# Two attention layers: scores and contexts as 64x64 fp32 tiles, scores one pair late, contexts between the outputs

## The chip, the cores and the metric

The kernel runs on one core of one Trainium2 chip. Its time is the device time of the whole program in microseconds (us), one launch. TensorE multiplies matrices (PE in the rows; PEld is its loading of weights), VectorE (DVE), ScalarE (ACT) and GpSimd (POOL) work element by element, SyncE (SP) issues most transfers. TensorE writes to PSUM, eight banks of 128 partitions by 512 fp32.

## The reference

16 sequences of 64 tokens and 256 features pass through two blocks. Each block is a gated attention over a latent context, then a gated mixture of experts (the experts are not touched by the change). Cut to the attention of layer 0 (layer 1 has no rotary tables):

```python
q_big = rope(einsum('bshk,hkq->bshq', (hidden_q @ Wq.T), w_kc_q))      # 16 heads, 192 wide
q_r   = einsum('bshq,hqr->bhsr', q_big, W_qr)
k_r   = einsum('bld,hdr->bhlr', kv_r, W_kr)                            # context: 64 tokens, 64 wide
attn  = softmax(einsum('bhsr,bhlr->bhsl', q_r, k_r), axis=-1)
ctx_c = einsum('bhsl,bld->bhsd', attn, kv_r)
out   = einsum('bhsd,hkd->bhsk', ctx_c, w_kc_kv) ... @ Wo.T
x     = x + tanh(gate) * out
```

## The kernel before

The 1024 tokens are 8 tiles of 128 (two sequences, or batches, each). The 16 heads are 8 pairs, and each layer loops over the pairs. Every engine has its own program, written by hand; each executes its instructions in order and waits on semaphores. So the order of lines within an engine's `body` is the order of work.

The weights are folded first, so that a pair's query for the scores is a 128 x 1024 matrix `G`: rows 0 to 63 are the first head's query in the space of the context, rows 64 to 127 the second's. In layer 0 TensorE computes rotary latents (`query_latents`, L626: six groups `(h, j)`, half of the tokens `h` and chunk `j`, six products of 512 columns each). VectorE multiplies each group by the tables (`rope(i, n)`, L1245: two instructions, or four for the shared chunk `j = 2`). TensorE then multiplies with `Wp` (L673) in two halves of the tokens, and ScalarE copies the result to `G`. In layer 1 `G` comes straight from `queries` (L704).

Large products that need precision go as three single-pass products ("fp32r"): both operands are split into an upper part, copied by ScalarE, and the rest, which VectorE forms by subtraction ("lower"). Other products are fp32; the trace records each of those (except transposes) twice.

Scores (L563): the keys lie block-diagonally in `kbd`, so that for one batch one product of a 128x64 stationary part of `G` with 128 columns gives both heads' scores. Bank 6 holds tiles 0 to 3, bank 7 tiles 4 to 7, and each half has a signal of its own. VectorE takes the maximum and subtracts it (`softmax_shift`, L1206), ScalarE takes the exponential, VectorE the sums and reciprocals (`softmax_sums`, L1217), GpSimd multiplies (L473; VectorE does it for the last pair). TensorE transposes the tiles (L574), ScalarE copies the transposed probabilities to `PT`, VectorE forms their lower part (`transposed_lower`, L1188). In layer 0 the scores of a pair are TensorE's last work in its body, and the transposes come in the next body behind the latents; in layer 1 the transposes come behind `t1` and `out_weights`, then `m` (both prepare the next pair's weights), then the scores.

Behind the loop (`context_and_output`, L589) the contexts of all 16 batches are computed (three single-pass products with the block-diagonal values `vbd` each; six batches have seven of their eight pairs done while the last softmax runs). ScalarE and VectorE split them into `PT`, and then eight outputs of 24 products follow, each added to the stream by VectorE (`add_output`, L1230), which goes on to the next layer norm.

Expert weights are loaded into the places of `vbd` and `PT`; `room_for` (L309) holds SyncE back until these are free.

## Time and profile before

| | us |
|---|---|
| runs (median of 3) | 560.87 (559.91 to 2458.62) |
| profiled execution | 564.37 |
| its span, first to last instruction | 562.5 |
| busy in the span: PE, PEld, DVE | 457.0, 367.6, 369.1 |
| busy in the span: ACT, POOL | 171.5, 136.8 |
| mean granted TensorE clock | 0.895 |

The terms of a sum are read from the profiled execution and belong to its 564.37; what lies around the span is 1.87. Layer 0's last normalisation starts at 183.23 and the next stage's transposes at 213.71; in layer 1 the same two are at 402.69 and 433.30. In a row of the timeline the time is a start from the span's beginning, followed by how long the instruction (or `xN` of them) took; what stands in brackets is the engine's idle time before it and what ended that.

### The profile page before, as it was taken

The page shows a single profiled execution, that of the slowest core. Times are in us where ns is not written, and L with a number is a line of the kernel's source. Part 1 is how long each engine was busy: PE and PEld are TensorE (multiplying, and loading weights), DVE is VectorE, ACT ScalarE, POOL GpSimd, SP SyncE. Part 2 cuts the span into 40 slices and gives each one's busy share as a digit, 9 for nine tenths or more (in the row PEclk, how much of TensorE's full clock was granted, in tenths as well). Part 3 has the DMA queues.
Part 4 walks back from the last instruction along what each step waited for, and adds up shares of the span by engine and source line. Part 5 has one row for each costly group of instructions (what it writes and reads, how often), then busy time and mean ns, then how long its engine had stood idle before and what let it go on. Part 6 is the DMA issues. An engine that isn't in the chain of part 4 may idle for free.

```text
span 562.5 us, 8968 instructions
## 1 busy us (share of the span) xinstructions
PE 457.0 (81%) x2894; PEld 367.6 (65%) x2894; DVE 369.1 (66%) x969; ACT 171.5 (30%) x412; POOL 136.8 (24%) x146
## 2 busy tenths in 40 slices
PE   4599999999999997366994479999899755999900
PEld 4368667766766897245873368888799643788800
DVE  5988889888988854733554647668865574455632
ACT  2234232232213602012540135565531101455400
POOL 4815101100110000064406302221100007452073
PEclk9889999999999999567998579999999669799955
DMA  7302211220122061023535204420057103467243
GB/s 258 120 1 75 76 32 44 75 75 3 71 73 73 1 238 62 2 85 94 151 104 163 65 2 144 129 93 19 2 188 298 37 2 102 108 155 134 85 114 110
DMA packets 27424, 51.48 MB, mean 92 GB/s; under 512 B 5184, under 2 KB 16832, under 8 KB 27392
## 3 DMA queue, kind: packets, MB, share of 16 engines
q1 hardware_dynamic: 23264, 39.79, 20.8%
q0 software_dynamic: 4128, 11.28, 8.7%
q8 instruction: 19, 0.31, 0.2%
q14 instruction: 13, 0.11, 0.1%
HBM read 40.83 MB, written 10.22 MB: 91 GB/s over the span
## 4 chain that ended last, share of the span: by engine, by line
PE 58%; issue 16%; DVE 12%; POOL 8%; DMA 3%; another core or an unknown queue 1%; ACT 1%; POOLq 0%; SPq 0%; DVEq 0%
PE ps L861 10%; PE ps L673 8%; PE ps L521 7%; PE ps L523 7%; PE ps L522 7%; POOL qc L502 5%; PE ps L886 4%; POOL probs L473 2%; PE ps L569 2%; PE ps L827 2%; PE ps L621 2%; PE ps L542 2%; PE ps L579 1%; PE ps L871 1%; DMA W<-attn 1%
## 5 line engine op out<-in xcount | busy, mean ns | idle before, releaser
L486 POOL DMA_INDIRECT qb<-stream_rows,gather_rows x54 | 51.5, 953 | 175.5 <-DVE gather_rows L1393 141.1
L473 POOL TENSOR_TENSOR probs<-probs,rowrec 128x512 f32<-128x512 f32 x28 | 28.6, 1043 | 165.4 <-DVE rowrec L1224 165.4
L861 PE MATMUL ps<-experts_s,ring 128*128 x216 | 61.2, 409 | 5.9 <-issue 5.4
L1186 DVE TENSOR_TENSOR big<-ps,big 128x512 fp32r<-128x512 f32 (+3 forms) x80 | 46.6, 629 | 20.9 <-ACT big L932 20.7
L932 ACT ACTIVATE big<-ps 128x512 fp32r<-128x512 f32 (+3 forms) x80 | 41.1, 564 | 59.3 <-PE ps L579 53.9
L1435 DVE SCALAR_TENSOR_TENSOR silu<-silu,ps 128x128 f32<-128x128 f32 x62 | 17.7, 286 | 60.4 <-ACT silu L1083 34.8
L521 PE MATMUL ps<-xs_hi,A_hi 128*128 128x512 f32 x128 | 53.4, 417 | 4.4 <-DVE xs_lo L1181 4.4
L521 PE MATMUL ps<-big 128*128 128x256 f32 (+3 forms) x172 | 52.3, 304 | 0.0
L523 PE MATMUL ps<-big 128*128 128x256 f32 (+3 forms) x172 | 51.7, 301 | 0.0
L522 PE MATMUL ps<-big 128*128 128x256 f32 (+3 forms) x172 | 51.7, 301 | 0.0
L522 PE MATMUL ps<-xs_lo,A_hi 128*128 128x512 f32 x128 | 51.5, 402 | 0.0
L523 PE MATMUL ps<-xs_hi,A_lo 128*128 128x512 f32 x128 | 51.5, 402 | 0.0
L861 PEld LDWEIGHTS ps<-experts_s,ring 128*128 128x128 f32 x216 | 39.9, 206 | 10.7 <-issue 6.9
L932 ACT ACTIVATE ring<-ps 128x128 f32<-128x128 f32 (+1 forms) x116 | 32.8, 326 | 38.5 <-PE ps L827 20.7
L502 POOL DMA_INDIRECT qc<-expert_rows,slot_i x32 | 30.3, 948 | 52.2 <-DMA expert_rows<-G 43.0
L542 PE MATMUL ps<-ident,qb 128*128 128x128 f32 x64 | 13.8, 377 | 26.9 <-DVE qb L1173 25.4
L886 PE MATMUL ps<-experts_s,ring 128*128 x108 | 33.8, 398 | 1.0 <-issue 1.0
L521 PEld LDWEIGHTS ps<-big 128*128 128x128 f32 x172 | 32.9, 191 | 1.7 <-DVE big L1186 0.4
L1212 DVE TENSOR_REDUCE rowmax<-ps 128x8 f32<-128x512 f32 x32 | 21.8, 683 | 18.4 <-PE ps L569 18.4
L938 ACT ACTIVATE qb<-X,shift,rstd 128x256 f32<-128x256 f32 x16 | 8.7, 593 | 82.0 <-DVE shift L1169 64.4
L523 PEld LDWEIGHTS ps<-big 128*128 128x128 f32 x172 | 32.9, 191 | 1.0
L522 PEld LDWEIGHTS ps<-big 128*128 128x128 f32 x172 | 32.9, 191 | 0.9
(140 smaller groups left out, 934.1 us busy)
## 6 DMA issues: line engine op xcount, KB each, us to landing
experts_s<-ffn SPq DMA_DIRECT2D x24, 384.0 KB, 5.5
expert_rows<-G SPq DMA_DIRECT2D x54, 128.0 KB
W<-attn SPq DMA_DIRECT2D x8, 704.0 KB, 4.1
W<-attn SPq DMA_DIRECT2D x8, 672.0 KB, 4.2
W<-attn SPq DMA_DIRECT2D x16, 320.0 KB, 4.3
stream_rows<-qb SPq DMA_DIRECT2D x16, 128.0 KB, 1.8
X<-x SPq DMA_DIRECT2D x4, 256.0 KB, 5.3
out<-X SPq DMA_DIRECT2D x8, 128.0 KB
```

Of the source, the lines that this page charges most:

```text
L473: nc.gpsimd.tensor_tensor(part, part, rowrec[:, 4 * h:4 * h + 4, :].unsqueeze(3).to_broadcast([P, 4, 2, L]), ALU.mult).then_inc(s.p, 1)
L486: nc.gpsimd.indirect_dma_start(XG[:, u, :], None, rows_d[n], bass.IndirectOffsetOnAxis(gather_rows[:, b:b + 1], 0)).then_inc(xg_landed[u], 16)
L502: nc.gpsimd.indirect_dma_start(CG[:, use % CG_RING, :], None, hidden_d[n], bass.IndirectOffsetOnAxis(slot_i[:, t, k:k + 1].bitcast(U32), 0 ...
L521: nc.tensor.matmul(dst, lhs[0], rhs[0], start=start, stop=False)
L522: nc.tensor.matmul(dst, lhs[0], rhs[1], start=False, stop=False)
L523: return nc.tensor.matmul(dst, lhs[1], rhs[0], start=False, stop=stop)
L542: last = nc.tensor.transpose(psum[banks[b]][:, (2 * c + k) * P:(2 * c + k + 1) * P], xn[:, t, c * P:(c + 1) * P], ident[:])
L673: last = nc.tensor.matmul(psum[4 + h][a * DC:(a + 1) * DC, :], Wp[:, k, a * DC:(a + 1) * DC], rows[:, a, h * HALF:(h + 1) * HALF], start=( ...
L861: last = nc.tensor.matmul(psum[GU_BANK + u][:, 0:GU], rows[c], cols[c], start=(c == 0), stop=(c == NCH - 1))
L886: nc.tensor.matmul(psum[OUT_BANK + i % 2][:, 0:DM], ring[i % 2][:, DM:], cols, start=True, stop=True).then_inc(s.d.sem, 1)
L932: return nc.scalar.activation(dst, src, ACT.Copy)
L1186: V.tensor_tensor(dst, src, upper.bitcast(F32), ALU.subtract).then_inc(done, 1)
```

## The change

The scores become, for each batch and each head, a product of a 64x64 part of `G` with the 64 columns of a plain `keys`. Head `k` goes to bank `6 + k`; in odd batches the row halves are swapped (`a = k ^ b`), so that in a bank each half of the partitions is written from one row half of the array. One signal follows all 32 products. The softmax steps run over heads `k` instead of halves of the tiles. The transposes wait for both multiplications.

In layer 0 the scores of pair `i - 1` move into body `i`, behind the second group of latents; transposes go between the two halves of the products with `Wp`. VectorE's order becomes rope 0 and 1, maximum and subtraction, rope 2 to 4, sums, rope 5.

Probabilities are no longer split: `PT` is fp32, `transposed_lower` goes, and a context is, for each batch and head, one fp32 product of 64x64 values with up to 512 columns. The contexts go to `CT`, a ring of three tiles, in six banks; three tiles are computed ahead, and the others each between two outputs, which use banks 6 and 7 in turn. VectorE's lowering of the contexts moves into `add_output`. The block-diagonal operands, their zeroing and their copies go. Expert weights of both layers now start at the place of `xs`, `A` and `PT`, and `room_for` waits for the last queries instead of the contexts.

```diff
-            end = EXPERT0[n] + (e + 1) * PACKF
-            if e < E1:
-                engine.wait_ge(at[n].c, NB)
-                if end > PT0:
-                    engine.wait_ge(at[n].o, (end - PT0 - 1) // (2 * TOK) + 1)
+            if e == E1:
+                return
+            queried = at[0].q if n == 0 else at[1].g
+            engine.wait_ge(queried, (6, 2)[n] * HP)
+            end = (e + 1) * PACKF
+            if end > PT0:
+                engine.wait_ge(at[n].c, 2 * ((end - PT0 - 1) // TILE + 1))
...
+            def scores(s):
+                for t in range(NT):
+                    for b in range(2):
+                        tok = t * P + b * S
+                        for k in range(2):
+                            a = slice((k ^ b) * DC, ((k ^ b) + 1) * DC)
+                            last = nc.tensor.matmul(psum[6 + k][b * S:(b + 1) * S, t * L:(t + 1) * L],
+                                                    G[a, tok:tok + S], keys[a, 2 * t + b, :],
+                                                    start=True, stop=True)
+                last.then_inc(s.s, 1)
+            def transposes(s, i, banks, halfway=None):
+                pe.wait_ge(s.p, 2 * i + 2)
                 for h in range(2):
-                    pe.wait_ge(s.g_ev, 2 * i + h + 1)
-                    for t in range(4):
-                        for b in range(2):
-                            tok = (4 * h + t) * P + b * S
-                            last = nc.tensor.matmul(psum[6 + h][b * S:(b + 1) * S, t * P:(t + 1) * P],
-                                                    G[:, tok:tok + S], kbd[:, 2 * (4 * h + t) + b, :],
-                                                    start=True, stop=True)
-                    last.then_inc(s.s, 1)
-            def transposes(s, i, banks):
-                for h in range(2):
-                    pe.wait_ge(s.p, 2 * i + h + 1)
+                    if h and halfway:
+                        halfway()
                     for t in range(4):
                         last = nc.tensor.transpose(psum[banks[h]][:, t * P:(t + 1) * P],
                                                    probs[:, 4 * h + t].rearrange("p a l -> p (a l)"), ident[:])
                     last.then_inc(s.t, 1)
-            def context(b, pairs):
+            def context(t, pairs):
                 cols = slice(pairs.start * S, pairs.stop * S)
-                return product(psum[b % 8][:, cols], cut(vbd, slice(None), b),
-                               [PT[:, b // 2, a, pairs, b % 2 * S:(b % 2 + 1) * S] for a in range(2)])
-            def context_and_output(s, n):
-                early = 6
-                pe.wait_ge(kv_ready, 4)
+                for b in range(2):
+                    bank = psum[(2 * t + b) % (2 * CT_RING)]
+                    for k in range(2):
+                        rows, a = slice(k * L, (k + 1) * L), slice((k ^ b) * DC, ((k ^ b) + 1) * DC)
+                        last = nc.tensor.matmul(bank[a, cols], values[rows, 2 * t + b, :],
+                                                PT[rows, t, pairs, b * S:(b + 1) * S], start=True, stop=True)
+                return last
+            def output(s, t):
+                pe.wait_ge(s.c_ev, 2 * t + 2)
+                if t >= 2:
+                    pe.wait_ge(s.x, t - 1)
+                for p in range(HP):
+                    last = product(psum[6 + t % 2][:, 0:DM], [CT[:, t % CT_RING, a, p, :] for a in range(2)],
+                                   cut(N, slice(None), p), start=(p == 0), stop=(p == HP - 1))
+                last.then_inc(s.o, 1)
+            def context_and_output(s, n, before_scores=None):
+                pe.wait_ge(context_step, ROWS_READY)
                 pe.wait_ge(s.t_ev, 2 * HP - 2)
                 pe.wait_ge(s.n_ev, HP)
-                for b in range(early):
-                    context(b, slice(0, HP - 1))
+                context(0, slice(0, HP - 1))
+                if n == 1:
+                    pe.wait_ge(s.g_ev, 2 * HP)
+                    scores(s)
+                for t in range(1, CT_RING):
+                    context(t, slice(0, HP - 1))
                 transposes(s, HP - 1, (6, 7))
                 pe.wait_ge(s.t_ev, 2 * HP - 1)
-                for b in range(NB):
-                    if b == 6:
-                        pe.wait_ge(s.t_ev, 2 * HP)
-                    if b >= 8:
-                        pe.wait_ge(s.c_ev, b - 7)
-                    context(b, slice(HP - 1, HP) if b < early else slice(0, HP)).then_inc(s.c, 1)
+                for t in range(CT_RING):
+                    context(t, slice(HP - 1, HP)).then_inc(s.c, 2)
+                pe.wait_ge(s.t_ev, 2 * HP)
                 for t in range(NT):
                     if t == NT - 1:
                         transpose_tiles(n, 0, (0, 1))
-                    pe.wait_ge(s.c_ev, max(2 * t + 2, t + 9))
-                    for p in range(HP):
-                        last = product(psum[t][:, 0:DM], [PT[:, t, a, p, :] for a in range(2)],
-                                       cut(N, slice(None), p), start=(p == 0), stop=(p == HP - 1))
-                    last.then_inc(s.o, 1)
+                    output(s, t)
+                    if t + CT_RING < NT:
+                        pe.wait_ge(s.c_ev, 2 * t + 2)
+                        context(t + CT_RING, slice(0, HP)).then_inc(s.c, 2)
...
                         pe.wait_ge(s.a_ev, 2 * i + 2)
                         pe.wait_ge(s.wp_ev, i)
+                        query_latents(0, (0,))
+                        pe.wait_ge(s.g_ev, 2 * i)
+                        query_latents(0, (1,))
+                        scores(s)
                         pe.wait_ge(s.n_ev, i)
-                        query_latents(0)
-                        pe.wait_ge(s.g_ev, 2 * i)
+                        query_latents(0, (2,))
                     query_latents(1)
-                    if not first:
-                        transposes(s, i - 1, (6, 7))
...
                     for h in range(2):
+                        if h and not first:
+                            transposes(s, i - 1, (6, 7))
...
                     if first:
-                        pe.wait_ge(kbd_ready, 1)
-                    else:
-                        pe.wait_ge(s.t_ev, 2 * i)
-                    scores(s, i)
+                        pe.wait_ge(keys_ready, 1)
...
-                        transposes(s, i - 1, (0, 1))
+                        transposes(s, i - 1, (0, 1), lambda: pe.wait_ge(s.g_ev, 2 * i + 2))
                     if not final:
+                        if first:
+                            pe.wait_ge(s.g_ev, 2)
                         pe.wait_ge(s.t1_ev, i + 2)
                         m(W[1 - u], 3)
-                    scores(s, i)
+                    scores(s)
...
-                    act.wait_ge(s.c, b + 1)
-                    copy(PT[:, b // 2, 0, :, b % 2 * S:(b % 2 + 1) * S],
-                         psum[b % 8][:].rearrange("p (h s) -> p h s", h=HP)).then_inc(s.c_hi, 1)
+                    act.wait_ge(s.c, 2 * (b // 2) + 2)
+                    if b >= 2 * CT_RING:
+                        act.wait_ge(s.o, b // 2 - CT_RING + 1)
+                    copy(CT[:, b // 2 % CT_RING, 0, :, b % 2 * S:(b % 2 + 1) * S],
+                         psum[b % (2 * CT_RING)][:].rearrange("p (h s) -> p h s", h=HP)).then_inc(s.c_hi, 1)
...
-            def transposed_lower(s, i, banks):
-                for h in range(2):
-                    dve.wait_ge(s.t_hi, 2 * i + h + 1)
-                    hi, lo = (PT[:, 4 * h:4 * h + 4, a, bass.ds(i, 1), :].rearrange("p t a k -> p t (a k)")
-                              for a in range(2))
-                    lower(lo, psum[banks[h]][:].rearrange("p (t k) -> p t k", k=P), hi, s.t_ev)
...
-            def context_lower(s):
-                for b in range(NB):
+            def context_lower(s, t):
+                for b in (2 * t, 2 * t + 1):
                     dve.wait_ge(s.c_hi, b + 1)
-                    hi, lo = (PT[:, b // 2, a, :, b % 2 * S:(b % 2 + 1) * S] for a in range(2))
-                    lower(lo, psum[b % 8][:].rearrange("p (h s) -> p h s", h=HP), hi, s.c_ev)
+                    hi, lo = (CT[:, t % CT_RING, a, :, b % 2 * S:(b % 2 + 1) * S] for a in range(2))
+                    lower(lo, psum[b % (2 * CT_RING)][:].rearrange("p (h s) -> p h s", h=HP), hi, s.c_ev)
...
             def softmax_shift(s, i):
-                for h in range(2):
-                    dve.wait_ge(s.s, 2 * i + h + 1)
-                    sc = psum[6 + h][:].rearrange("p (t a l) -> p t a l", t=4, a=2)
-                    mx = rowmax[:, 4 * h:4 * h + 4, :]
+                dve.wait_ge(s.s, i + 1)
+                for k in range(2):
+                    sc = psum[6 + k][:].rearrange("p (t l) -> p t l", t=NT)
+                    mx = rowmax[:, :, k]
...
+                V.scalar_tensor_tensor(X[:, t, :], psum[6 + t % 2][:, 0:DM], tgate[:, g:g + 1], X[:, t, :],
                                        ALU.mult, ALU.add).then_inc(s.x, 1)
+                if t + CT_RING < NT:
+                    context_lower(s, t + CT_RING)
...
                     if not first:
+                        rope(i, 0)
+                        rope(i, 1)
                         softmax_shift(s, i - 1)
-                        rope(i, 0)
-                        softmax_sums(s, i - 1)
-                        rope(i, 1)
-                    rope(i, 2)
-                    for n in range(3, 6):
+                    for n in range(2, 5):
                         rope(i, n)
                     if not first:
-                        transposed_lower(s, i - 1, (6, 7))
+                        softmax_sums(s, i - 1)
+                    rope(i, 5)
```

## Rows read from the trace of the kernel before

**Rows 1.** Timeline, layer 0, one pair: start us, us, engine, line, operation [idle before]

```profile
101.72 0.69 DVE L1212 TENSOR_REDUCE rowmax<-ps 128x8 f32<-128x512 f32 x1 [2.02 <-PE ps L569]
...
102.52 0.50 PE L521 MATMUL ps<-xs_hi,A_hi 128*128 128x512 f32 x1
...
103.79 0.40 PE L523 MATMUL ps<-xs_hi,A_lo 128*128 128x512 f32 x1
...
116.40 1.29 DVE L1186 TENSOR_TENSOR big<-ps,big 128x512 f32 x2
...
117.31 1.03 PE L673 MATMUL ps<-qc,Wp 128*64 128x512 f32 x4
...
119.89 1.85 PE L569 MATMUL ps<-kbd,G 128*64 128x128 f32 x30
...
120.98 0.69 DVE L1212 TENSOR_REDUCE rowmax<-ps 128x8 f32<-128x512 f32 x1 [2.03 <-PE ps L569]
```

**Rows 2.** Stretches: us, busy (count) of PE, PEld, DVE, ACT, POOL, PEclk, DMA, GB/s

```profile
24.60:31.40 6.80, 5.05 (x17) 4.07 (x18) 6.16 (x11) 4.28 (x6) 5.91 (x6) 0.50 0.00 1
...
102.50:121.70 19.20, 19.13 (x120) 13.31 (x118) 16.89 (x29) 5.30 (x10) 2.05 (x2) 1.00 0.16 55
...
437.60:441.00 3.40, 1.13 (x11) 1.03 (x10) 2.95 (x19) 0.09 (x1) 0.00 (x0) 1.00 0.00 0
...
441.00:444.40 3.40, 2.46 (x11) 2.02 (x11) 1.74 (x15) 2.19 (x4) 0.00 (x0) 0.50 0.46 154
```

**Rows 3.** Chain that ended last, in order of time: start us, us, what

```profile
42.81 1.79 PE ps L569 x32
...
367.74 0.79 POOL probs L473
...
376.33 0.79 POOL probs L473
```

**Rows 4.** Timeline, stage behind layer 0, columns as in rows 1

```profile
178.07 0.69 DVE L1212 TENSOR_REDUCE rowmax<-ps 128x8 f32<-128x512 f32 x1 [2.32 <-PE ps L569]
...
183.23 0.69 DVE L1227 TENSOR_TENSOR probs<-probs,rowrec 128x512 f32<-128x512 f32 x1
...
183.98 0.66 PE L579 MATMUL ps<-ident,probs 128*128 128x128 f32 x4 [0.76 <-DVE probs L1227]
...
184.67 9.69 ACT L932 ACTIVATE big<-ps 128x512 fp32r<-128x512 f32 x17 [0.81 <-PE ps L579]
...
185.30 10.25 DVE L1186 TENSOR_TENSOR big<-ps,big 128x512 fp32r<-128x512 f32 x17 [0.72 <-ACT big L932]
...
193.55 0.28 PE L521 MATMUL ps<-big 128*128 128x256 f32 x1
...
213.71 1.03 PE L542 MATMUL ps<-ident,qb 128*128 128x128 f32 x8
```

**Rows 5.** Groups by shape (busy us, mean ns, idle); two timeline rows

```profile
L673 PE MATMUL ps<-qc,Wp 128*64 128x512 f32 x64 | 16.9, 604 | 0.4
...
119.03 0.15 PEld L673 LDWEIGHTS ps<-qb,Wp 128*64 128x64 f32 x2 [0.28 <-issue]
...
450.62 0.36 PE L806 MATMUL ps<-mask,ones 128*128 128x16 f16 x8
```

**Rows 6.** Timeline, layer 1, one pair, columns as in rows 1

```profile
367.74 2.04 POOL L473 TENSOR_TENSOR probs<-probs,rowrec 128x512 f32<-128x512 f32 x2 [6.55 <-DVE rowrec L1224]
...
369.51 1.09 PE L579 MATMUL ps<-ident,probs 128*128 128x128 f32 x8
...
370.44 1.00 PE L766 MATMUL ps<-T,W 128*128 128x64 f32 x8
...
371.37 1.97 PE L569 MATMUL ps<-kbd,G 128*64 128x128 f32 x32
...
372.69 0.68 DVE L1212 TENSOR_REDUCE rowmax<-ps 128x8 f32<-128x512 f32 x1
```

**Rows 7.** Page, part 2: GB/s moved, in 40 equal slices

```profile
GB/s 258 120 1 75 76 32 44 75 75 3 71 73 73 1 238 62 2 85 94 151 104 163 65 2 144 129 93 19 2 188 298 37 2 102 108 155 134 85 114 110
```

More of the change, by code:

```diff
@@ L75, in build @@
         X = sb("X", [P, NT, DM])
+        with nc.sbuf_tensor("experts_s", [P, PT0 + NT * TILE], F32) as experts_s:
+            pass
         xs = split("xs", [P, NCH, TOK])
+        A = split("A", [P, NCH, 2 * DQ])
+        PT = sb("PT", [P, NT, HP, P])
+        CT = sb("CT", [P, CT_RING, 2, HP, P], F32R)
+        N = split("N", [P, HP, DM])
         ident = sb("ident", [P, P])
-        kbd = sb("kbd", [P, NB, 2 * L])
-        with nc.sbuf_tensor("experts_s", [P, N0 + 2 * HP * DM], F32) as experts_s:
-            pass
-        big = sb("big", [P, N0 + 2 * HP * DM], F32R)
-        vbd = [big[:, a * VBD:(a + 1) * VBD].rearrange("p (b d) -> p b d", b=NB) for a in range(2)]
-        PT = big[:, PT0:N0].rearrange("p (t a h k) -> p t a h k", t=NT, a=2, h=HP)
-        N = [big[:, N0 + a * HP * DM:N0 + (a + 1) * HP * DM].rearrange("p (h d) -> p h d", h=HP) for a in range(2)]
+        keys = sb("keys", [P, NB, L])
+        values = sb("values", [P, NB, DC])
         W = [sb(f"W{u}", [P, max(PACK0, PACK1)]) for u in range(2)]
-        WF = [sb(f"WF{u}", [P, PACKF]) for u in range(2)]
+        shared_s = sb("shared_s", [P, PACKF])
         stats = sb("stats", [P, NT, 6])
@@ L140, in build @@
         kvT_s, kvTrot_s = probs[:].rearrange("p t a l -> p (t a) l"), G[:].rearrange("p (b l) -> p b l", b=NB)
-        kv_s = [WF[u][:, 0:HALF].rearrange("p (b l) -> p b l", b=NB // 2) for u in range(2)]
+        kv_s = [values[:, u * NB // 2:(u + 1) * NB // 2] for u in range(2)]
         rope_s = [kvTrot_s[:, u * NB // 2:(u + 1) * NB // 2] for u in range(2)]
@@ L419, in _ @@
         def _(pool):
-            nc.gpsimd.memset(kbd[:], 0.0).then_inc(zeros_ready, 1)
-            for part in vbd:
-                nc.gpsimd.memset(part.bitcast(F32), 0.0).then_inc(zeros_ready, 1)
             nc.gpsimd.memset(ones16[:], 1.0).then_inc(zeros_ready, 1)
@@ L952, in whole_tiles, with exps @@
                     copy(xnT[:, :, tk], psum[banks[b]][:].rearrange("p (c k) -> p c k", c=NCH)).then_inc(ln[n].whole.sem, 1)
-            def exps(s, i, h):
-                act.wait_ge(s.sub, 2 * i + h + 1)
-                part = probs[:, 4 * h:4 * h + 4]
+            def exps(s, i, k):
+                act.wait_ge(s.sub, 2 * i + k + 1)
+                part = probs[:, :, k, :]
                 nc.scalar.activation(part, part, ACT.Exp).then_inc(s.exp, 1)
@@ L1006, in body @@
                     queries(s, i)
-                def context_rows_upper():
-                    for half, cols in ((slice(0, L), slice(0, DC)), (slice(L, P), slice(DC, 2 * DC))):
-                        for u in range(2):
-                            last = copy(vbd[0][half, u * NB // 2:(u + 1) * NB // 2, cols], kv_s[u][half])
-                    last.then_inc(vbd_hi, 1)
                 normalise(0, 0)
@@ L1215, in softmax_shift @@
                                     ALU.subtract).then_inc(s.sub, 1)
             def softmax_sums(s, i, normalise=False):
-                for h in range(2):
-                    part, rec = probs[:, 4 * h:4 * h + 4], rowrec[:, 4 * h:4 * h + 4, :]
-                    dve.wait_ge(s.exp, 2 * i + h + 1)
-                    V.tensor_reduce(rowsum[:, 4 * h:4 * h + 4, :], part, AX, ALU.add).then_inc(s.sum, 1)
-                    dve.wait_ge(s.sum, 2 * i + h + 1)
-                    V.reciprocal(rec, rowsum[:, 4 * h:4 * h + 4, :]).then_inc(s.rec, 1)
+                for k in range(2):
+                    part, rec = probs[:, :, k, :], rowrec[:, :, k]
+                    dve.wait_ge(s.exp, 2 * i + k + 1)
+                    V.tensor_reduce(rowsum[:, :, k], part, AX, ALU.add).then_inc(s.sum, 1)
+                    dve.wait_ge(s.sum, 2 * i + k + 1)
+                    V.reciprocal(rec, rowsum[:, :, k]).then_inc(s.rec, 1)
@@ L1291, in attention0 @@
                 softmax_sums(s, HP - 1, normalise=True)
-                transposed_lower(s, HP - 1, (6, 7))
-                context_lower(s)
+                for t in range(CT_RING):
+                    context_lower(s, t)
             def m_lower(i, bank=3):
@@ L1318, in attention1 @@
                 softmax_sums(s, HP - 1, normalise=True)
-                transposed_lower(s, HP - 1, (6, 7))
-                context_lower(s)
+                for t in range(CT_RING):
+                    context_lower(s, t)
             route_step, route_steps = sem("route_step"), [0]
```

70 lines of the change are left out of this document (24 added, 46 removed).

## The prediction

> **What bounds the kernel now.** I read the page's slices of the span first (for what the transfers do), then the stretches by engine, the chain that ended last, and the order of time inside one repetition of each attention loop and of the stage after it. The change touches two attention layers (8 pairs of heads each) and the "context and output" stage behind each; the expert stages keep their work.
>
> In layer 0 a pair takes 19.26 us, from one maximum (L1212) to the next [rows 1], and TensorE is busy in practically all of it, 19.13 of 19.20, VectorE in 16.89 [rows 2]. VectorE is nearly as tight: from the first maximum (101.72) to the end of the last rotary product (116.40, where the next instruction starts) it runs without a break for 14.68 us [rows 1]. The second half of the products with `Wp` (L673), which needs that last rotary product, starts only at 117.31 [rows 1]. So today TensorE is late there by 0.91, and VectorE has that much to spare.
>
> In layer 1 a pair takes 8.59 us (GpSimd's multiplication, 367.74 to 376.33) [rows 3], and it is a chain: maximum, exponential, sums, GpSimd's multiplication, transposes, `m`, scores, maximum. TensorE fills its waits with work of the next pair.
>
> Behind each loop, from the end of the last normalisation (183.23 + 0.69 = 183.92) to the transposes of the next stage at 213.71, there are 29.79 us [rows 4]; there TensorE is the bound again: the last outputs start at 193.55 and seven of them fill the time to 213.71, 2.88 each [rows 4].
>
> **The change part by part.**
>
> *Scores.* 16 fp32 products of 128x64 by 128 columns become 32 of 64x64 by 64 columns. An fp32 product leaves two records (32 now per pair); 64 in the new form. Two column tiles run side by side now: one L673 record lasts 604 ns on the mean [rows 5], yet 12 follow one another in 119.89 - 117.31 = 2.58 us, 0.215 each [rows 1]. The columns are as many in all (64 x 64 = 32 x 128); if the two row halves run side by side as the two column halves do, four records are at work and not two: half of today's 1.75 to 1.79, 0.87 us [rows 1, 3]. No row shows row halves at work together or records following so closely, so the bounds are 0.87 (array) and, by eight small products that took 0.36 us, 0.045 a record, 2.9 us [rows 5]. I take 0.87 to 1.0: the paired weight loads, 64 columns each, are both over within 0.15 us [rows 5], so issue is not at its limit now.
>
> The Trainium skill, TensorE: Matmul & The Clock Gate, section "Wait — 56ns, not 53.3ns?", says that matmuls do not start closer together than about 25 ns however few their columns. By that rule 64 records take 1.6 us and scores gain almost nothing; the sum by it is that of the second rival below. No row here tests it with tiles.
>
> *Scores one pair late, layer 0.* The scores leave the end of the body and go behind two of the next body's latents. Count from P, the end of the second half of the products. The first latents take, from first start to last end, 103.79 + 0.40 - 102.52 = 1.67 [rows 1]; with 0.15 for the change of tile and 0.06 for the semaphore (183.92 to 183.98 [rows 4]) rope 0 starts at P + 1.88. The second latents need 1.40 (six steps of 0.233), rope 0 only about 1.19, so VectorE waits 0.21. Then it runs the same instructions as now without a break: rope 1, the maximum and subtraction, ropes 2 to 4, sums, rope 5. The scores are there in time: P + 0.15 + 2.80, and 1.09 to 1.25 from their start to the maximum (119.89 to 120.98 [rows 1]), so P + 4.2, when VectorE gets there at 4.47. So the next second half starts at 1.88 + 0.21 + 14.68 + 0.06 = 16.83 and ends 2.58 later: **19.41 a pair, 0.15 more than now, seven times: +1.1.** TensorE has 0.9 less to do in that time, but the loop is now VectorE's chain plus one group of latents, where before it was that chain plus half the scores (1.09) with TensorE late. The removed lowering of the transposes (1.29 per pair, `x2` at 116.40 [rows 1]) goes from the place behind the chain, where VectorE now waits anyway, and so gives nothing. GpSimd's two multiplications (2.04 [rows 6]) end about 1.5 after the sums, while rope 5 needs 2.8: hidden; without that cover transposes would hold back the products.
>
> *Layer 1.* The transposes now wait for both multiplications, and one signal follows all the scores. From the maximum at 372.69 - 8.59 = 364.10 to the end of GpSimd's second, 369.78: 5.68. Semaphore 0.06, eight transposes 0.93 (369.51 to 370.44), `m` 0.93 (to 371.37) [rows 6], scores 1.09 to 1.32 to the maximum (from 119.89 to 120.98 [rows 1], or 371.37 to 372.69 [rows 6]); I take 1.25. That is 8.85, **+0.26 a pair, seven times: +1.8.** That a pair's first four transposes used to run under the second multiplication, and now don't, costs what the shorter scores give. The lowering here was off the path too.
>
> *Contexts and outputs.* A batch's context was three single-pass products of 512 columns; a tile's is now four fp32 products of 64x64 by 512 (8 records). At four side by side a tile needs a quarter of 8 times 0.43 (an L673 record's share of two: 2 x 0.215 [rows 1]), 0.86, with a change of tile 1.0; if rows do not overlap, 1.7. From the end of the normalisation M: transposes of both halves; then on ScalarE two copies of them and two of contexts, 0.57 each (9.69 / 17), and on VectorE two lowerings, 0.60 each (10.25 / 17) [rows 4], in a row with waits between; the first output starts at about M + 3.9. Seven outputs (20.16) and five contexts between them (5.0) give M + 29.1, where before it was 29.79: **-0.7 per layer.** In the ring, `output(t+3)` waits for a lowering issued behind `add_output(t)`, 3.9 us a tile against some 2.1 on VectorE: hidden, also under the rstd chain. In layer 0 the last scores now come after one context and the eviction of `G`, P + 1.0 instead of P, and both banks must be full before the maximum: M, which comes 5.85 after the maximum's start (178.07 to 183.92 [rows 4]), is 1.2 later, at P + 8.15. **Layer 0 +0.5, layer 1 -0.7.**
>
> *What stands still.* Three tiles' contexts are done early as before, now 0.75 each (0.86 x 448 / 512). So TensorE has nothing from about P + 3.6 (scores until 2.0, two contexts) to P + 8.2 in layer 0 (4.6 us), and in layer 1, where three contexts lie in that gap, some 3.6 us; then again about 1.6 before the first output. A stretch of 3.40 us with 1.13 busy was followed by a granted clock of 0.50 (1.2 instead of 2.4 GHz), and another fall lasted 6.80 us [rows 2]. At half clock transposes (0.93) and the last contexts (0.4) double, and outputs lose about 0.8: 2.1 per layer. Bounds: 0 if the clock holds, 3.8 if it stays down 3.4 longer. **+4.2.**
>
> *No cost.* The zeroing of the block-diagonal operands, their copies and GpSimd's lowering go: the first scores followed the products on the chain that ended last [rows 3], so they hid under those. Experts may load earlier: their transfers ran in the slices around 408 to 436 us (188 and 298 GB/s [rows 7]) and are first read about 30 us after; earlier buys nothing, and their buffers hold no live data by then.
>
> **Sum:** 1.1 + 1.8 + 0.5 - 0.7 + 4.2 = +6.9. The profiled execution took 564.37 (span 562.50), so 571.3 by its time; the median of the runs shown is 560.87, 3.5 lower, so **567.8** as forecast.
>
> **The rivals.**
>
> *TensorE was the bound, and its saving arrives.* For it: 19.13 of 19.20 busy [rows 2]. If VectorE's chain is shorter than I put it (its instructions have new shapes), layer 0 gives 0.87 a pair, -6.1 for seven; with the clock held as well: 560.87 - 6.1 + 1.8 + 0.5 - 0.7 = 556.4. Against it: 14.68 without a break, and the latents now inside the loop. 18 in 100.
>
> *Slower: issue sets the scores.* Place: the 64 records. If they take 1.79 as now, the maximum in layer 0 waits 4.2 + 0.92 - 4.47 = 0.65 a pair (+4.6), in layer 1 0.92 a pair (+6.4), 0.9 more at the last pair: +11.9, 579.7; at 2.9 us some 595. It decides from scores of about 1.1 us on. For it: 64 instead of 32 records and no row with closer starts; against it: two loads within 0.15 [rows 5]. 20 in 100.
>
> *Row halves do not run together.* Then scores stay at 1.79 and each of five contexts in two layers costs 0.85 more: +11.9 + 8.5, 588.2. The trace has column halves at work together only. Of it the Trainium skill, TensorEngine Tiling (Array Packing), section "Key Properties", says that tiles load weights and multiply independently, four of 64x64. 8 in 100.
>
> **How the numbers follow.** My case: 47 in 100; its own range is 563 (clock holds) to 572 (stays down longer). Faster in a way I don't see, under 550: 7. The range 553 to 582 leaves out the rows that don't overlap, the unseen gains and the upper end of the issue case: about 19 in 100. About 2% (11.2 us) is what a measurement of this kernel can tell from no change; below 549.7 is faster, above 572.1 slower. Faster 0.08; slower: 17 of the issue case, the 8, and 2 of mine, 0.27; same 0.65.
>
> **What would show it.** Layer 0: maximum to maximum 19.4, with VectorE unbroken from rope 1 to rope 5 and TensorE waiting for it at L673's second half; 18.4 would be the first rival. Scores: 64 records in about 0.9 us, or 1.6 and more. Layer 1: 8.85 between GpSimd's multiplications. Behind the loops: a granted clock of 0.50 for some us, and 29 us from M to the next stage's transposes plus that loss. A clock at 1.00 there, or context groups of 1.7, proves those terms wrong.

## The result, and the profile after

| | before | changed |
|---|---|---|
| median, us | 560.87 | 567.73 (564.73 to 569.51) |
| ratio | | 1.0133, 95% interval 1.0100 to 1.0166 |
| profiled execution; its span | 564.37; 562.5 | 564.73; 562.9 |
| mean granted clock in the profile | 0.895 | 0.880 |

The changed kernel is 1.3% slower. A second pair, run side by side, gave 569.2 against 561.59 (ratio 1.0125, 1.0093 to 1.0158). The profiled execution of the changed kernel was its fastest; that of before was slower than all its other runs but the one of 2458.62, which is in no ratio here. So the two spans differ by only 0.4 us. For the comparison of stages a second profile of each is used below (spans 563.8 and 559.6).

Layer 0, one pair of the changed kernel, columns as in [rows 1]; then the same stretch and one pair of layer 1, columns as in [rows 2]:

```profile
114.64 0.65 PE L677 MATMUL ps<-qc,Wp 128*64 128x512 f32 x2
...
117.36 0.50 PE L505 MATMUL ps<-xs_hi,A_hi 128*128 128x512 f32 x1
...
119.07 0.69 DVE L1240 TENSOR_TENSOR qc<-ps,cosQ_s 128x512 f32<-128x512 f32 x1 [3.10 <-PE ps L507]
...
120.35 1.16 PE L554 MATMUL ps<-keys,G 64*64 64x64 f32 x64
...
121.66 0.68 DVE L1199 TENSOR_REDUCE rowmax<-ps 128x8 f32<-128x512 f32 x1
...
127.73 0.68 DVE L1240 TENSOR_TENSOR qs<-ps,sinQ_s 128x512 f32<-128x512 f32 x1
...
128.46 0.74 PEld L534 LDWEIGHTS ps<-W 128*128 128x128 f32 x6 [0.28 <-DVE qs L1240]
...
132.78 1.09 PE L566 MATMUL ps<-ident,probs 128*128 128x128 f32 x8
...
133.22 0.69 DVE L1240 TENSOR_TENSOR qb<-ps,sinQ_s 64x512 f32<-64x512 f32 x1
...
133.96 0.14 PEld L677 LDWEIGHTS ps<-qc,Wp 128*64 128x64 f32 x2 [0.33 <-DVE qb L1240]
133.96 0.65 PE L677 MATMUL ps<-qc,Wp 128*64 128x512 f32 x2
```

```profile
114.64:133.96 19.32, 19.16 (x150) 12.34 (x150) 15.84 (x28) 5.29 (x11) 2.06 (x2) 1.00 0.16 54
...
340.61:349.45 8.84, 7.80 (x110) 6.63 (x110) 5.07 (x11) 4.63 (x11) 2.05 (x2) 1.00 0.39 117
```

From one second half of the products with `Wp` to the next (114.64 to 133.96) there are 19.32 us; the mean over six pairs is 19.30 (before 19.25). The scores' 64 records take 1.16 us from first start to last end. TensorE is still busy in 19.16 of 19.32, as it was before [rows 2]. But a busy row covers short waits, and the weight loads (PEld) show two, both for VectorE: the second group of weights starts at 128.46, just behind rope 3 (127.73 + 0.68), and the second half of the products at 133.96, just behind rope 5 (133.22 + 0.69). In the kernel before, neither place waits for VectorE. In layer 1 a pair has gone from 8.59 to 8.84, and TensorE's busy time there leaves a full microsecond open.

Timeline of layer 1, one pair; it answers to [rows 6]:

```profile
340.61 2.05 POOL L458 TENSOR_TENSOR probs<-probs,rowrec 128x512 f32<-128x512 f32 x2 [22.78 <-DVE rowrec L1211]
...
342.71 1.09 PE L566 MATMUL ps<-ident,probs 128*128 128x128 f32 x8 [1.04 <-POOL probs L458]
...
343.64 1.00 PE L768 MATMUL ps<-T,W 128*128 128x64 f32 x8
...
344.58 1.16 PE L554 MATMUL ps<-keys,G 64*64 64x64 f32 x64
...
345.80 0.69 DVE L1199 TENSOR_REDUCE rowmax<-ps 128x8 f32<-128x512 f32 x1 [0.28 <-PE ps L554]
```

The chain can be read in one go: TensorE waits 1.04 for GpSimd, then transposes, `m` and scores follow one another, then the maximum.

Timeline behind layer 0 (it answers to [rows 4]), and three stretches by engine: the fall of the clock, and from the last normalisation to the next stage's transposes in both layers; last, for comparison, the first part of that stage in the kernel before:

```profile
183.16 1.97 PE L566 MATMUL ps<-ident,probs 128*128 128x128 f32 x8 [4.47 <-DVE probs L1214]
...
187.71 0.55 PE L505 MATMUL ps<-N_hi,CT 128*128 128x256 f32 x1 [1.74 <-DVE CT L1180]
...
192.95 1.09 PE L577 MATMUL ps<-PT,values 64*64 64x512 f32 x8
...
193.97 0.38 PE L505 MATMUL ps<-N_hi,CT 128*128 128x256 f32 x1
```

```profile
182.50:192.70 10.20, 7.80 (x55) 7.32 (x56) 4.28 (x7) 4.13 (x8) 0.00 (x0) 0.50 0.53 197
183.10:216.20 33.10, 31.30 (x241) 26.09 (x242) 17.90 (x48) 10.64 (x20) 0.00 (x0) 0.85 0.20 70
403.90:435.80 31.90, 30.10 (x241) 24.89 (x242) 17.91 (x48) 10.64 (x20) 0.00 (x0) 0.89 0.39 129
```

```profile
183.90:193.50 9.60, 9.52 (x52) 8.15 (x53) 8.88 (x16) 8.42 (x16) 0.00 (x0) 1.00 0.01 2
```

TensorE stands still for 4.47 us, and the granted clock then is 0.50 for 10.2 us, where before it stayed at 1.00. Eight transposes take 1.97 and not 1.09, the first output 5.24 (187.71 to 192.95). The stage is 33.1 us long and not 29.8; in layer 1 31.9.

### The profile page after: what moved, and what is told of

Its sections match the earlier page's. It is cut to its first block, busy times and chain, and to the rows that moved or that the text cites. A ratio compares the mean times of both kernels' runs of the same rounds, so it can differ in the third digit from the quotient of the medians.

```text
span 562.9 us, 9995 instructions
## 1 busy us (share of the span) xinstructions
PE 447.3 (79%) x3450; PEld 342.8 (61%) x3450; DVE 348.7 (62%) x935; ACT 167.2 (30%) x407; POOL 126.8 (23%) x139
## 4 chain that ended last, share of the span: by engine, by line
PE 44%; DVE 24%; issue 19%; POOL 6%; DMA 4%; ACT 1%; another core or an unknown queue 1%; POOLq 0%; SPq 0%; DVEq 0%
PE ps L862 10%; PE ps L505 5%; PE ps L507 4%; PE ps L506 4%; PE ps L677 4%; PE ps L887 4%; DVE qb L1240 4%; POOL qc L487 4%; PE ps L829 2%; DVE qc L1240 2%; POOL probs L458 2%; DVE rowmax L1199 2%; DVE qs L1240 2%; PE ps L577 2%; DVE rowsum L1209 2%
## 5 line engine op out<-in xcount | busy, mean ns | idle before, releaser
L933 ACT ACTIVATE ring<-ps 128x128 f32<-128x128 f32 (+1 forms) x116 | 33.1, 325 | 36.9 <-PE ps L829 21.6
L505 PE MATMUL ps<-N_hi,CT 128*128 128x256 f32 x128 | 39.3, 307 | 3.5 <-DVE CT L1180 3.5
L506 PE MATMUL ps<-N_lo,CT 128*128 128x256 f32 x128 | 37.8, 295 | 0.0
L507 PE MATMUL ps<-N_hi,CT 128*128 128x256 f32 x128 | 37.7, 294 | 0.0
L959 ACT ACTIVATE probs<-probs 128x512 f32<-128x512 f32 x32 | 20.2, 632 | 55.2 <-DVE probs L1201 55.2
L1240 DVE TENSOR_TENSOR qc<-ps,cosQ_s 128x512 f32<-128x512 f32 x32 | 22.0, 688 | 23.4 <-PE ps L507 22.6
L505 PEld LDWEIGHTS ps<-xs_hi,A_hi 128*128 128x128 f32 x128 | 24.6, 192 | 17.5 <-DVE xs_lo L1175 6.9
L505 PEld LDWEIGHTS ps<-N_hi,CT 128*128 128x128 f32 x128 | 26.2, 205 | 11.9 <-issue 11.9
L1077 ACT ACTIVATE silu<-ps 128x128 f32<-128x128 f32 x62 | 17.2, 278 | 49.1 <-PE ps L862 40.1
L566 PE MATMUL ps<-ident,probs 128*128 128x128 f32 x128 | 18.9, 294 | 16.2 <-DVE probs L1214 8.2
L566 PEld LDWEIGHTS ps<-ident,probs 128*128 128x128 f32 x128 | 14.8, 148 | 26.6 <-POOL probs L458 16.8
L1180 DVE TENSOR_TENSOR CT<-ps,CT 128x512 fp32r<-128x512 f32 x32 | 20.2, 683 | 15.5 <-ACT CT L933 15.5
## 6 DMA issues: line engine op xcount, KB each, us to landing
expert_rows<-G SPq DMA_DIRECT2D x54, 128.0 KB
stream_rows<-qb SPq DMA_DIRECT2D x16, 128.0 KB, 1.8
out<-X SPq DMA_DIRECT2D x8, 128.0 KB
```

The source lines that it names most:

```text
L505: nc.tensor.matmul(dst, lhs[0], rhs[0], start=start, stop=False)
L506: nc.tensor.matmul(dst, lhs[0], rhs[1], start=False, stop=False)
L507: return nc.tensor.matmul(dst, lhs[1], rhs[0], start=False, stop=stop)
L566: last = nc.tensor.transpose(psum[banks[h]][:, t * P:(t + 1) * P], probs[:, 4 * h + t].rearrange("p a l -> p (a l)"), ident[:])
L933: return nc.scalar.activation(dst, src, ACT.Copy)
L1240: return V.tensor_tensor(dst.rearrange("p (b s) -> p b s", s=S), psum[n][half, :].rearrange("p (b s) -> p b s", s=S), tbl[half, j, :].unsq ...
```

## The experiments

Each of these is the changed kernel with one edit, unless it is said otherwise; `...` marks where an edit is cut. The medians stand against 569.2 for the changed kernel, measured with the first four of them, and 561.2 to 561.6 for the one before, measured beside each.

**The changed kernel again.**

> The changed kernel once more, as the base for the others of this call: about 567 us. Theory A (the start became cheaper, because the zeroing went): the first second half of the products with Wp of layer 0 again starts some 2.5 us earlier than in the first trace of before. Theory B (two executions of one program differ by that much): it starts 1 to 3 us away from where it started in the first trace of the change. The periods should repeat to 0.05 us: 19.31 in layer 0, 8.85 in layer 1.

Measured: 569.2. Periods 19.30 and 8.85. The last of the first pair's products, which the loops' edits don't touch, starts at 37.7 us here and at 39.7 in the first trace; over ten profiles of kernels with the same start it lies between 37.7 and 41.8, and with it goes how long the clock stands at 0.5 near 22 us (3.4 in the earliest, 10.2 in the latest two, 6.8 in most). The two traces of before give 41.1 and 42.2. So most of the 2.5 us by which the first trace of the change was ahead there is spread between executions (theory B); whether the removed zeroing gave one microsecond of it stays open.

**The clock held behind the loops.**

```
+                for _ in range(5 if n == 1 else 4):
+                    context(2, slice(0, HP - 1))
                 transposes(s, HP - 1, (6, 7))
...
                 pe.wait_ge(s.t_ev, 2 * HP)
+                bridge(7, 7)
```

> The changed kernel with work that changes nothing in the two places behind each loop where TensorE stands still: the third tile's contexts are computed again (5 times in layer 0, 4 in layer 1), and 7 identity products go to a free bank before the first output. Theory (the fall of the granted clock to 0.5 is what the gap costs): the clock stays at 1.00 there, the transposes take 1.09 and not 1.97 us, the first output 2.9 and not 5.2; from the end of the last normalisation to the next stage's transposes about 30 us and not 33.2 and 32.0; 3.3 and 1.8 us gained, about 562.5 in all. Rival (the longer stage comes from the outputs and contexts themselves, not from the clock): the stage stays above 31.5 us in both layers and the time at 567.

Measured: 563.86, 5.3 less. The same two stretches by engine, and the first transposes and output of layer 0:

```profile
184.30:214.40 30.10, 29.74 (x255) 24.53 (x256) 17.90 (x48) 10.62 (x20) 0.00 (x0) 1.00 0.22 81
404.40:434.50 30.10, 29.71 (x254) 24.50 (x255) 17.93 (x48) 10.62 (x20) 0.00 (x0) 1.00 0.42 136
```

```profile
184.36 1.09 PE L566 MATMUL ps<-ident,probs 128*128 128x128 f32 x8 [0.71 <-DVE probs L1217]
185.70 0.58 PE L577 MATMUL ps<-PT,values 64*64 64x64 f32 x24 [0.25 <-ACT PT L936]
```

The clock stays at 1.00, the transposes take 1.09, both stages 30.1. 3.0 and 1.8 us come back in the profile: the gap's price, as the theory has it. What is left, 30.1 against 29.8 before, belongs to contexts and outputs.

**`m` ahead of the transposes, layer 1.**

```
-                    if not first:
-                        transposes(s, i - 1, (0, 1), ...)
                     if not final:
                         pe.wait_ge(s.t1_ev, i + 2)
                         m(W[1 - u], 3)
+                    if not first:
+                        transposes(s, i - 1, (0, 1), ...)
                     scores(s)
```

> The changed kernel with m moved ahead of the transposes in layer 1, into the 1.04 us in which TensorE waits for GpSimd, and ScalarE's copy of M ahead of its copies of the transposes. Theory (layer 1 is the chain maximum, sums, GpSimd, transposes, m, scores, maximum): m leaves the chain, 8.85 becomes 7.9 to 8.1, seven times, about 561.5 in all. Rival (TensorE or the making of M is the bound behind the chain): the period stays above 8.5 us, because the queries then wait for M or TensorE is late for the transposes; 565 or more.

Measured: 565.04 (552.23 to 566.74; the 552.23 stands alone, and no profile shows it). The period is 8.02:

```profile
353.97 1.10 PE L768 MATMUL ps<-T,W 128*128 128x64 f32 x8
355.06 1.09 PE L566 MATMUL ps<-ident,probs 128*128 128x128 f32 x8
356.08 1.16 PE L554 MATMUL ps<-keys,G 64*64 64x64 f32 x64
```

`m` now runs where TensorE waited, and the scores follow the transposes at once. 0.83 a pair, 5.0 us in six periods: the period does what the theory says, and the chain is confirmed. The time falls by 4.2 and misses the 561.5 of the theory: the stage behind takes 33.1 and not 31.9 (the fall of the clock lasts longer), which takes 1.2 back.

**Scores in their own pair again, layer 0.** The scores return to the end of their pair's body, transposes and softmax steps to the places that they had before.

```
-                        query_latents(0, (1,))
-                        scores(s)
...
                         last.then_inc(s.g, 1)
+                    scores(s, second_half)
```

> The changed kernel with one part undone: in layer 0 the scores of a pair are again the last work of its own body, the transposes stand between the latents and the next weights, and the softmax steps come first in VectorE's order; tiles, PT, contexts and ring stay as changed. Theory 1, the prediction's (the period is VectorE's 14.68 us plus what is between the products and its first instruction): with scores of 1.1 us ready 1.3 after the products, 1.4 + 14.7 + 2.6 gives 18.7 a pair and not 19.31, and the last normalisation 1 us earlier; about 562.5. Theory 2 (TensorE is full, and what tile changes cost is what the scores save): the undone order has two tile changes fewer (products in one piece, latents in one piece), and TensorE's own sum is 18.6 to 18.8, so the same gain with VectorE waiting. Rival (scores one pair late is what carries the change): 19.3 or more, at or above 567.

Measured: 568.12, period 19.45. Both theories wanted 18.7, and both miss. The maximum now waits for the second eviction of `G` and for all 32 products. It starts 1.74 behind the products (118.17 to 119.91), where in before the first half of the tiles was enough (1.09 after the products [rows 1]); rope 3 is then late for TensorE (its next weights wait until 111.28 for a rope whose second part starts at 110.54). With a head in each bank there is no half to begin with. The run is not the old order alone: the scores are split, and between their halves a small product waits for the eviction, so they take 1.77 from their start to the next work (118.17 to 119.94) and not 1.09. So it shows that the old order, done this way, costs 0.15 a pair more than the new one, not that late scores carry the change; in the whole, 568.12 against 569.2, it is no slower.

**Latents early, layer 0.**

```
                     for h in range(2):
                         if h and not first:
                             transposes(s, i - 1, (6, 7))
+                        if h and not final:
+                            pe.wait_ge(s.a_ev, 2 * i + 4)
+                            query_latents(0, (0,))
```

> The changed kernel with the first group of the next pair's latents computed ahead of the second half of the products with Wp in layer 0 (the lower parts of the next weights then come ahead of rope 5). VectorE no longer waits for products and latents (4.5 us) between two pairs; TensorE's work is the same, in one more piece. Theory 1, the prediction's (VectorE's chain plus one group of latents sets the period): 19.31 falls to about 18.5, about 563 in all. Theory 2 (TensorE is full all the same: of the 0.8 us that the scores save, the changes between whole-array and tiled work that the new order adds take 0.5 to 0.6, and it waits only 0.25 a pair): 19.0 to 19.2, 567 to 568.

Measured: 569.41, period 19.23; 0.07 comes of it, not 0.8, as theory 2 says. The wait for rope 5 is gone, but the new piece costs nearly as much: transposes and the first two groups of latents take 0.85 + 1.56 + 1.66 where they took 1.18 + 2.95. And the wait for rope 3 is still there:

```profile
129.33 0.74 PEld L534 LDWEIGHTS ps<-W 128*128 128x128 f32 x6 [0.27 <-DVE qs L1242]
```

So the run does not free TensorE of VectorE altogether; it shows that an extra piece eats such a gain.

**Two tiles at a time.**

```
-                for t in range(NT):
-                    for b in range(2):
-                        for k in range(2):
+                for k in range(2):
+                    for t in range(NT):
+                        for b in range(2):
```

> The changed kernel with the loops of the scores turned, head outside, so that in each run of 32 records only two of the four 64x64 tiles take turns. The products are the same. Theory (the 1.1 us come from four tiles at work together): two at a time need 64 x 0.107 / 4 = 1.7 us; layer 0 is 0.5 to 0.7 a pair longer, layer 1 0.6 to 0.7, the end of layer 0 0.6, about 577 in all. Rival (the records' issue sets 1.1 us, however the tiles are ordered): 1.1 us again and no difference.

Measured: 579.17 (ratio to before 1.0312, 1.0269 to 1.0355); periods 19.96 and 9.58, so 0.66 and 0.73 longer.

```profile
121.74 1.91 PE L554 MATMUL ps<-keys,G 64*64 64x64 f32 x64
```

The same 64 products, with two tiles taking turns instead of four, take 1.91 and not 1.16. Four tiles do work together, row halves too, and it is the order of the records that lets them. The turned loops also send 32 products in a row to one bank, but that is not what costs: in both traces a tile begins a new record every 0.058 us, only with half as many tiles in the turn.

**Scores ahead of the products, layer 0.** The scores of pair `i - 1` go directly ahead of the products of pair `i`, the transposes of pair `i - 2` behind the latents; VectorE does six ropes, then maximum to sums.

```
                     query_latents(1)
+                    if not first and not second:
+                        transposes(s, i - 2, (6, 7))
...
                         out_weights(s, w, 2, WO0, WCK0)
+                        scores(s)
```

> The changed kernel with the scores of layer 0 moved once more: those of pair i-1 come directly ahead of the products with Wp of pair i, so that all tiled work of a pair is one piece, the six groups of latents and the transposes (of pair i-2) another; VectorE does all six ropes first, then maximum to sums. Theory 2 (TensorE's sum with the changes between the two kinds of work is the bound): two pieces instead of four save 0.5 to 0.6, its sum is 18.5 to 18.7 a pair, and the period with it, 5 us less in all, about 563. Theory 1 (VectorE's chain is): VectorE's rest between pairs stays, but only 10.3 of its work lies between latents and products, so this alone would give no more than the early latents do. Rival (a new wait, for the sums or for the eviction of the transposes): above 19 us.

Measured: 560.19 (ratio to before 0.9966, 0.9939 to 0.9992), 9 us less than the changed kernel. From scores to scores 18.24:

```profile
105.47 1.16 PE L554 MATMUL ps<-keys,G 64*64 64x64 f32 x64
106.56 1.08 PE L682 MATMUL ps<-qc,Wp 128*64 128x512 f32 x4
...
111.86 0.50 PE L505 MATMUL ps<-xs_hi,A_hi 128*128 128x512 f32 x1
...
120.20 1.03 PE L566 MATMUL ps<-ident,probs 128*128 128x128 f32 x8
121.07 1.47 PE L627 MATMUL ps<-W 128*128 128x192 f32 x8
...
123.71 0.50 PE L554 MATMUL ps<-keys,G 64*64 64x64 f32 x17
```

```profile
105.00:123.50 18.50, 18.50 (x154) 12.56 (x154) 16.22 (x28) 5.45 (x11) 2.05 (x2) 1.00 0.16 57
```

TensorE is busy in every one of the 18.50 us, and the period is its own sum. Set beside the pair of the changed kernel above, from each piece's first start to the next piece's: the products with `Wp` take 5.30 in one piece, twice 2.73 in two; the latents 8.34 instead of 2.99 + 5.58; the transposes 0.87 instead of 1.18; the three small groups of weights 2.64 instead of 3.04. That is 1.10 in all. Some 0.6 of it was waiting: about 0.2 for rope 5 behind the transposes, 0.25 for rope 3 at the weights, and 0.15 where the products no longer follow the last group of weights directly (they do in before, with the same 0.73 for that group). The other 0.5 is what the extra pieces cost, as theory 2 had it; the period is below its 18.5 because the waits go too. The split is an estimate from these slots.

**Expert weights late.** The loads wait for all contexts and the first outputs, as before.

> The changed kernel with the expert weights held back as before, until all contexts are computed and the first outputs are done. Theory (forecast at nothing: the loads are hidden either way): within 1 us of the changed kernel, 567 to 569. Rival (earlier loads are what makes the stretch from the transposes behind layer 1 to the end 127.3 and not 129.3): 1.5 to 2 us longer per layer, 570.5 to 573.

Measured: 570.19, between the ranges of theory and rival. The stretch decides: from the transposes behind layer 1 to the end 127.1, as in the changed kernel (127.2 and 127.4). There the loads are hidden either way. In layer 0 the like stretch (126.6) lies inside the spread of the other profiles (124.4 to 128.4) and tells nothing.

**The kernel before again.**

> The kernel before once more, for a second profile. If the parts that the change leaves as they are differ from execution to execution, the stretches from the start to GpSimd's first multiplication (51.55), from the transposes behind layer 0 to layer 1's first multiplication (128.1) and from the transposes behind layer 1 to the end (129.3) come out 1 to 4 us away from the first profile of before, and the periods (19.25 and 8.59) and the stages behind the loops (29.8) the same to 0.1. If they repeat to 0.3 us, the change does something to them that the prediction had not seen.

Measured: 561.36, span 559.6. Periods and stages repeat to 0.1 (29.80 and 29.75 behind the loops), the other three stretches are 50.4, 127.2 and 128.4, each 0.9 to 1.1 shorter than in the first profile.

**What gained, together.** First the clock and `m`, with 9 identity products in layer 1's last pair besides; then these and the scores ahead of the products.

> The two steps that were tried one by one, together: the filled gaps behind both loops and m ahead of the transposes in layer 1; besides, 9 identity products in the 2.2 us in which TensorE waits in layer 1's last pair. Theory (both losses are separate): period 8.0 in layer 1, no fall of the clock behind the loops, stages of about 30 us; against the changed kernel -5.3 and -5.9, 557.5 to 559, 0.5% faster than before. Rival (what the earlier m gains, a fall of the clock elsewhere takes back): 561 or more.

Measured: 558.69 (ratio to before 0.9949, 0.9915 to 0.9984); period 8.01, stages 30.07 and 30.06.

> All that gained, together: scores ahead of the products in layer 0, m ahead of the transposes in layer 1, the gaps behind both loops and in layer 1's last pair filled. Theory (the three losses are separate): 18.24 a pair in layer 0 and 8.01 in layer 1, clock at 1.00 behind the loops, stages of 30 us; from the changed kernel -8.5, -5.9 and -5.3, 548 to 551, 2% under before. Rival (they overlap, or a fall of the clock comes elsewhere): 553 or more.

Measured: 551.05 (ratio to before 0.9800, 0.9765 to 0.9835). The stage behind layer 0 in it:

```profile
176.40:206.60 30.20, 29.85 (x254) 24.69 (x255) 17.95 (x48) 10.64 (x20) 0.00 (x0) 1.00 0.19 67
```

18.25 a pair, 8.02, clock at 1.00. Each of the three gains is there at its size, so the losses were separate; the time falls by 18.2 of the 19.7 that they add up to, at the upper edge of the forecast. Without them the kernel with tiles is 10 us faster than the one before. How much the kernel before would gain from an earlier `m` of its own was not tried.

## Why the prediction came out, and where it did not

The time was forecast at 567.8 and is 567.73. The mechanisms of the two loops and of the clock held; that the sum meets the time to 0.1 us is luck, for terms of it miss by up to 1 us, and what was put at nothing came out at some -4. The terms, in us:

| term | forecast | measured | from |
|---|---|---|---|
| layer 0, seven pairs | +1.1 | +0.7 | last product of the first pair to that of the last: 134.34 before, 135.06 after |
| layer 1, seven pairs | +1.8 | +1.6 | 8.62 to 8.85, mean of six |
| last pair of layer 0 | +1.2 | +1.0 | last product to last normalisation, 7.36 to 8.37 |
| stage behind, clock held | -0.7, -0.7 | +0.3, +0.3 | 29.79 and 29.75 to 30.06 and 30.08 |
| fall of the clock | +4.2 | +4.8 (5.3 timed) | 33.07 - 30.06, 31.86 - 30.08; the held-clock run |
| all else | 0 | some -4 | below |

- **Scores, 0.87 to 1.0.** 1.09 from their first start to the next work's (120.35 to 121.44), 1.16 with the last one's end. Just under the 1.1 from which the second rival decides; the two-tile run, with scores of 1.91, shows about that rival's price (+10 of +11.9). By the rule of the Trainium skill, TensorE: Matmul & The Clock Gate, section "Wait — 56ns, not 53.3ns?", 64 records would need 1.6 us; the trace does not agree where four tiles take turns: 1.09, 0.017 a record.
- **Row halves.** They do run together: 1.16 against 1.91, and a tile's contexts take 1.02 and not 1.7. What the Trainium skill, TensorEngine Tiling (Array Packing), section "Key Properties", says of independent tiles agrees with it. The third rival is out.
- **Layer 0.** The period was forecast at 19.41 and is 19.30, by the path that was forecast. From the first latents to rope 0 it takes 1.71 (117.36 to 119.07; forecast 1.88), from there to the end of rope 5 14.84, with no break over 0.1 (to 133.91; forecast 0.21 of waiting and 14.68), then 0.05, and the second half takes 2.72 (forecast 2.58): 19.32 for this pair. The step that failed is "TensorE has 0.9 less to do in that time". The scores save 0.80 (1.89 to 1.09 as slots), but the products, cut in two, take 5.46 and not 5.20, and the transposes some 0.1 more: about 0.4 goes back into extra pieces, and TensorE waits for VectorE some 0.45 a pair, not the 1 us that the forecast left it. The term for a change of tile stood in the sum of the period once, on VectorE's path (0.15); it belonged in TensorE's sum at every cut. The number did not suffer, because VectorE's path is the longer one; but taking away only the wait for rope 5, with one more piece, gave 0.07, and taking away the cuts and the waits together 1.06.
- **Layer 1.** 8.85 forecast, 8.85 measured, by the same chain; moving `m` out of it took 0.83, against the 0.93 that `m` lasts.
- **Contexts and outputs.** A tile's cycle was forecast at 3.9 (2.88 + 1.0); it is 4.09 (1.02 and 3.07). Five cycles make the 1.0 by which the stage is longer than forecast. The outputs pay the change of tile that the contexts between them bring: the same mis-sized term. With 0.3 and 0.3 measured where -0.7 and -0.7 was forecast, this is the term that missed most.
- **The clock.** The mechanism was as forecast: two gaps behind each loop, then 0.50. The size, 2.1 per layer, was 3.0 and 1.8. A third gap was left out: in layer 1's last pair TensorE waits 2.2 us for GpSimd. In the second profile of the change the clock falls there too, and from GpSimd's last multiplication to the last normalisation it is 11.8 and not 10.2. Of the nine profiles in which nothing fills that gap seven show such a fall, the first of the change and the scores in their own pair not; the two of before have none (9.9).
- **No cost.** The loads are hidden, as forecast (shown for layer 1). But three stretches that the change leaves alone are shorter on the mean: to the first pair's products (41.1 and 42.2 before; 37.7 to 41.8), from the stage behind layer 0 to layer 1's first multiplication (128.1 and 127.2; 124.4 to 128.4, mean 126.4, where the clock fell behind the loop) and from the stage behind layer 1 to the end (129.3 and 128.4; 126.3 to 127.9, mean 127.2). Where the clock was held, the last is 128.0 to 128.3 again; so part of what a fall costs may come back in the next stage. That is argued from eight profiles with the fall and three without, not shown, and two profiles of before are too few to size it. Together these make some -4, against which the profiled terms sum to +8.7: the second pair of profiles differs by 4.2, the medians by 6.9 and 7.6. The rest lies in executions of which there is no profile.

## What to carry to other kernels

When work moves to array tiles, count pieces and not only columns: each time that TensorE goes over from whole-array work to tiles and back costs some 0.2 us here, and the cuts in one loop ate about half of what the tiles saved. Where two engines' sums are nearly equal, as here within 0.5 of 19.3, easing the one shows little until the other is eased too; read at the weight loads which one waits. And a gap of some 4 us in front of TensorE's densest stage is not free even when nothing waits for it: filling it with repeats of work already done was worth 3.0 us behind one loop and 1.8 behind the other.

## What the runs showed of the hardware

- 64 fp32 records in 64x64 tiles took 1.16 us when the four tiles took turns, 1.91 when two did: the order of issue decides how many tiles are at work. Each tile begins a record every 0.058 us in both.
- The same start took 37.7 to 41.8 us in ten profiles, with 3.4 to 10.2 us of clock at 0.50 in it: differences of this size between two single profiles say nothing about a change.
- A busy TensorE row can hide a wait: the group of weights at L622 has 1.45 to the next group's start in the changed kernel, where that group waits for rope 3, and 1.30 with the scores ahead of the products (L627), where it doesn't; its own busy time is 1.46 and 1.47.
